# A graph attention layer: the last row block in two halves, and the block in front of it loaded in pairs of chunks

## The edit

Block 6 (S - 2) is loaded in pairs of chunks like blocks 1 to 5, no longer in single chunks. Block 7 (S - 1) is worked on in 64 half steps: first all 32 steps over its first four tiles (FRONT), then all 32 over its last four (BACK), with operands of half the size; `signs`, `pos` and `neg` hold eight half steps, `turned` two. Its loads come in the same order, 8 chunks of the front half, then 6 chunks and 4 half chunks of the back half. The sums of the front half are copied out and finished while the back half runs, with GpSimd doing aggregate, ratio and Newton steps; behind the last matmul only the four tiles of the back half are left. The result of block 7 is stored in two parts.

```diff
+        def last_at(kind, k):
+
+            bank = acc[:, AB * kind + (1 if k % HALF == HALF - 1 else k // HALF * 2)]
+            return bank[:, 0:GC] if k % HALF == HALF - 1 else bank[:, GC * (k % HALF):GC * (k % HALF + 1)]
+
+        def last_banks(g):
+
+            return [(1, HALF * g + HALF - 1, HALF * g + HALF), (2 * g, HALF * g, HALF * g + HALF - 1)]
+
+
+        STEPS = 2 * ND
+        FULL = (S - 1) * ND
+
+        def slot(u):
+
+            return u // 2 % 4, slice(ROWS // 2 * (u % 2), ROWS // 2 * (u % 2) + ROWS // 2)
+
+        def slot32(u):
+
+            return u // 2 % 4, slice(ROWS // 4 * (u % 2), ROWS // 4 * (u % 2) + ROWS // 4)
...
-            if s == S - 1:
-                return [(D * c, D) for c in range(CH - 1)] + [(ND - D, D // 2), (ND - D // 2, D // 2)]
-            if s == S - 2:
-                return [(D * c, D) for c in range(CH)]
             if s == 0:
                 return [(0, D), (D, D)] + [(2 * D * m, 2 * D) for m in range(1, CH // 2)]
             return [(2 * D * m, 2 * D) for m in range(CH // 2)]
 
+        LAST = [(0, D * c, D) for c in range(CH)] + [(1, D * c, D) for c in range(CH - 2)] \
+            + [(1, ND - 2 * D + D // 2 * i, D // 2) for i in range(4)]
...
+            def load_last(n):
+
+                g, d0, doubles = LAST[n]
+                if g == 0:
+                    pool.wait_ge(turned_done, (S - 2) * ND + d0 + doubles)
+                m, left, w = d0 // (2 * D), 2 * P * (d0 % (2 * D)), 2 * P * doubles
+                nc.gpsimd.dma_start(marks4[:, m, HALF * g:HALF * g + HALF, left:left + w],
+                                    adj_halves[S - 1, g, :, :, 2 * P * d0:2 * P * d0 + w]).then_inc(last_loaded[n], 16)
...
+                    if s == S - 2:
+                        load_last(c)
+                    else:
+                        for d0, doubles in pieces(s + 1):
+                            if (d0 + doubles - 1) // D == c:
+                                load(s + 1, d0, doubles)
+
+            for n in range(CH, len(LAST)):
+                load_last(n)
+            banks_out(S - 1)
+            aggregate(nc.gpsimd, link, S - 2).then_inc(agg_ready, 1)
+            pool.wait_ge(x_loaded[1], 16)
+            rows = block_rows(S - 1)[:, BACK]
+            nc.gpsimd.tensor_scalar(rows, rows, -1.0, None, ALU.add).then_inc(x_lowered, 1)
+            quotient(S - 2)
+            elu_and_x(S - 2)
+            finish(S - 2)
+
+            pool.wait_ge(front_out, 4)
+            aggregate(nc.gpsimd, link, S - 1, FRONT).then_inc(agg_ready, 1)
+            quotient(S - 1, FRONT)
+            elu_and_x(S - 1, FRONT)
+            finish(S - 1, FRONT)
...
+            def half_sign(u):
+
+                d, half = u % ND, ROWS // 2 * (u // ND)
+                act.wait_ge(edges_made, 2 * (FULL - 4 + u // 2) + 1 if u < 8 else 2 * (FULL + u - 8) + 1)
+                a, i = slot(u)
+                for c in range(2):
+                    nc.scalar.activation(signs8[:, a, i, c], f1row[:, (S - 1) % 2, half:half + ROWS // 2], ACT.Relu,
+                                         bias=f2huge[:, 2 * d + c:2 * d + c + 1], scale=HUGE, saturate=False) \
+                        .then_inc(signs_made, 1)
+
+            def take_front():
+
+                act.wait_ge(agg_ready, S - 1)
+                for kind, done, count in ((0, pos_done, S), (1, main_done, FULL + ND)):
+                    act.wait_ge(done, count)
+                    for b, k0, k1 in last_banks(0):
+                        copy(raw[:, kind, k0:k1], acc[:, AB * kind + b, 0:GC * (k1 - k0)].rearrange("p (k c) -> p k c", c=GC)) \
+                            .then_inc(front_out, 1)
+
+            act.wait_ge(f1row_taken, (S - 1) * 2)
+            for u in range(STEPS):
+                if u == 4:
+                    take_sums(S - 2)
+                if u == 22:
+                    exp_below(S - 2)
+                if u == ND + 3:
+                    take_front()
+                if u == ND + 12:
+                    rows_out(S - 2)
+                if u == ND + 20:
+                    act.wait_ge(below_ready, S)
+                    nc.scalar.activation(below[:, FRONT], below[:, FRONT], ACT.Exp).then_inc(exp_ready, 1)
+                half_sign(u)
...
+            def half_with_sign(u):
+
+                n, d, (a, i) = FULL + u, u % ND, slot32(u)
+                dve.wait_ge(turned_done, n + 1)
+                dve.wait_ge(signs_made, n * 2 + 2)
+                dve.wait_ge(main_done, FULL - 4 + u // 2 + 1 if u < 8 else n - 7)
+                nc.vector.tensor_tensor(pos32[:, a, i], turned32[:, u % 2, 0:ROWS // 4], signs32[:, a, i], ALU.bitwise_and) \
+                    .then_inc(edges_made, 1)
+
+            def half_without_sign(u, made):
+
+                a, i = slot32(u)
+                dve.wait_ge(edges_made, made * 2 + 1)
+                nc.vector.tensor_tensor(neg32[:, a, i], turned32[:, u % 2, 0:ROWS // 4], pos32[:, a, i], ALU.bitwise_xor) \
+                    .then_inc(edges_made, 1)
+
+            def half_look(u):
+
+                dve.wait_ge(seen_made, FULL + u + 1)
+                part = seen[:, ROWS // 4 * (u % 2):ROWS // 4 * (u % 2) + ROWS // 4]
+                nc.vector.tensor_tensor(part, turned32[:, u % 2, 0:ROWS // 4], part, ALU.bitwise_or).then_inc(seen_made, 1)
+
+            def last_block():
+
+                count = [0]
+
+                def in_chain(ins):
+                    count[0] += 1
+                    linked(var_chain, (S - 2) * 7 + count[0], ins)
+
+
+
+                AT = [(10, 14, 22, S - 2, ALL), (ND + 11, ND + 15, ND + 21, S - 1, FRONT)]
+                for u in range(STEPS - 2):
+                    half_with_sign(u)
+                    half_look(u)
+                    half_without_sign(u, FULL + u)
+                    for quotient_at, split_at, spread_at, s, tiles in AT:
+                        if u == quotient_at:
+                            dve.wait_ge(agg_ready, s + 1)
+                            nc.vector.reciprocal(recip[:, tiles], sums[:, 0, tiles, F:F1]).then_inc(recip_ready, 1)
+                        if u == split_at:
+                            dve.wait_ge(ratio_ready, s + 1)
+                            split(tiles)
+                        piece = u - spread_at
+                        if piece == 0:
+                            dve.wait_ge(y_ready, s + 1)
+                            dve.wait_ge(dev_free, s * 16)
+                        if 0 <= piece < 5:
+                            if piece:
+                                dve.wait_ge(var_chain, (S - 2) * 7 + count[0])
+                            if piece + 1 < 5:
+                                spread(in_chain, block_rows(s)[:, tiles], tiles)[piece]().then_inc(var_chain, 1)
+                                count[0] += 1
+                            else:
+                                spread(in_chain, block_rows(s)[:, tiles], tiles)[piece]().then_inc(seed_ready, 1)
+                assert count[0] == 14
...
+            for u in (STEPS - 2, STEPS - 1):
+                half_with_sign(u)
+                half_look(u)
+            dve.wait_ge(edges_made, 2 * (FULL + STEPS - 2) + 2)
+            for u in (STEPS - 2, STEPS - 1):
+                half_without_sign(u, FULL + STEPS - 2)
...
+            link(nc.vector.tensor_tensor(lows, raw[:, 1, BACK, 0:F1], raw[:, 1, BACK, F1:GC], ALU.add))
+            link(nc.vector.tensor_tensor(lows, lows, ab[:, 1, (S - 1) * T + HALF:S * T].to_broadcast([P, HALF, F1]), ALU.mult))
...
+            def half_turn(u):
+
+                g, d = u // ND, u % ND
+                for n, (of, d0, _) in enumerate(LAST):
+                    if (of, d0) == (g, d):
+                        pe.wait_ge(last_loaded[n], 16)
+                for i in range(HALF):
+                    last = nc.tensor.transpose(turned[:, u % 2, P * i:P * i + P],
+                                               words[:, d // D % CH // 2, HALF * g + i, pairs_of(d % (2 * D))], ident16[:])
+                last.then_inc(turned_done, 1)
...
+            def half_weighted(kind, made, u):
+
+                g, d = u // ND, u % ND
+                a, _ = slot(u)
+                done = []
+                for c in range(2):
+                    t = 2 * d + c
+                    for i in range(HALF):
+                        k = HALF * g + i
+                        at_head = d == 0 and c == 0 and i % (HALF - 1) == 0
+                        if at_head:
+
+                            if g and i:
+                                pe.wait_ge(front_out, 2 * kind + 1)
+                            else:
+                                pe.wait_ge((high_free, low_free)[kind], (S - 1) * AB + (1 if i else 2 * g) + 1)
+                        first = ROWS // 2 * (u % 2) + P * i
+                        last = nc.tensor.matmul(last_at(kind, k), made[:, a, first:first + P, c], parts[:, t, kind],
+                                                start=at_head, stop=True, skip_group_check=True)
```

(189 more changed lines are left out.)

10 lines of the change are left out of this document (3 added, 7 removed).

## The program it belongs to

```python
h = x @ W
f1, f2 = h @ a[:64, 0], h @ a[64:, 0]
e = leaky_relu(f1[:, None] + f2[None, :], 0.01)
e = where(adj > 0, e, -1e12)
out = layernorm(x + elu(softmax(e, axis=1) @ h))     # eps 1e-5, over the 64 features
```

## Baseline

| | |
|---|---|
| median of three runs | 682.22 us |
| the profiled execution | 682.59 us, span 680.8 us |
| PE busy | 618.9 us, 91% |
| ScalarE busy | 571.4 us, 84% |
| VectorE busy | 545.6 us, 80% |
| GpSimd busy | 251.4 us, 37% |
| HBM read | 270.57 MB, 401 GB/s over the span |
| software DMA queue | 67.11 MB written, 99.9% of 16 engines |
| mean granted TensorE clock | 0.983 |

### One profiled run, no edit

One profiled execution on the slowest core, in us unless ns is written; L12 is line 12 of the kernel. 1 busy time (PEld: TensorE's weight loads), 2 busy tenths in 40 slices (PEclk: granted clock), 3 DMA queues, 4 the chain that ended last, 5 costly groups with the idle time before them and its releaser, 6 DMA issues.

```text
span 680.8 us, 23324 instructions
## 1 busy us (share of the span) xinstructions
PE 618.9 (91%) x10472; PEld 613.1 (90%) x10472; DVE 545.6 (80%) x954; ACT 571.4 (84%) x597; POOL 251.4 (37%) x334
## 2 busy tenths in 40 slices
PE   5789988999989998999899999899999999999890
PEld 5689988999989998999899999899999999989890
DVE  4698777888858896788878898688987889788886
ACT  3699885999759995999869998599969999699941
POOL 4299941620242229712225202542135234511030
PEclk9899999999989999999899999999999999999996
DMA  9999999999999999999999999999999999999920
GB/s 172 108 108 109 109 109 108 108 109 108 119 109 108 109 109 119 108 109 110 109 118 108 109 109 116 111 109 109 108 117 108 107 107 113 112 107 107 95 34 18
DMA packets 49015, 72.87 MB, mean 107 GB/s; under 512 B 1808, under 2 KB 25360, under 8 KB 48912
## 3 DMA queue, kind: packets, MB, share of 16 engines
q0 software_dynamic: 44352, 67.11, 99.9%
q10 hardware_dynamic: 3248, 2.92, 1.5%
q1 hardware_dynamic: 1312, 1.31, 0.6%
HBM read 270.57 MB, written 2.10 MB: 401 GB/s over the span
## 4 chain that ended last, share of the span: by engine, by line
PE 71%; POOL 9%; DMA 8%; DVE 4%; ACT 3%; another core or an unknown queue 3%; issue 2%; ACTq 0%; DVEq 0%
PE acc L927 53%; PE turned L911 13%; DMA marks<-in_adj_dram 7%; POOL parts L270 2%; ACT signs L538 2%; POOL parts L266 2%; POOL sums L265 2%; PE acc L864 2%; PE acc L892 1%; PE acc L885 1%; DMA w_in<-in_L_gnn_W_dram 1%; POOL tree L420 1%; POOL tree L429 1%; POOL marks L388 1%
## 5 line engine op out<-in xcount | busy, mean ns | idle before, releaser
L538 ACT ACTIVATE signs<-f1row,f2huge 128x1024 fp8e4<-128x1024 f32 x512 | 541.4, 1147 | 15.4 <-DVE edges L672 12.1
L927 PE MATMUL acc<-parts,edges 128*128 128x130 f16 x8192 | 511.0, 221 | 6.4 <-DVE edges L672 3.3
L927 PEld LDWEIGHTS acc<-parts,edges 128*128 128x128 fp8e5 x8192 | 478.3, 98 | 8.0 <-DVE f1row L613 4.6
L672 DVE TENSOR_TENSOR edges<-turned,signs 128x512 int32<-128x512 int32 x256 | 176.8, 691 | 103.4 <-PE turned L911 94.5
L911 PE MATMUL turned<-ident,marks 128*128 128x128 bf16 x2048 | 156.4, 219 | 30.5 <-DMA marks<-in_adj_dram 28.2
L699 DVE TENSOR_TENSOR seen<-turned,seen 128x512 int32<-128x512 int32 x256 | 174.3, 681 | 0.0
L678 DVE TENSOR_TENSOR edges<-turned,edges 128x512 int32<-128x512 int32 x256 | 174.3, 681 | 0.0
L911 PEld LDWEIGHTS turned<-ident,marks 128*128 128x128 bf16 x2048 | 125.6, 98 | 34.0 <-DVE edges L678 17.6
L388 POOL DMA_DIRECT2D marks<-in_adj_dram x84 | 64.4, 770 | 240.8 <-PE turned L911 234.3
L503 ACT COPY raw<-acc 128x390 f32<-128x390 f32 (+1 forms) x48 | 18.4, 456 | 62.1 <-PE acc L927 61.3
L321 POOL TENSOR_TENSOR tiny<-tiny 128x8 f32<-128x8 f32 x21 | 4.2, 200 | 55.0 <-DVE tiny L316 53.9
(11 more groups left out here) (116 smaller groups left out, 197.1 us busy)
## 6 DMA issues: line engine op xcount, KB each, us to landing
marks<-in_adj_dram POOLq DMA_DIRECT2D x46, 1024.0 KB, 53.3
marks<-in_adj_dram POOLq DMA_DIRECT2D x34, 512.0 KB, 60.7
out_dram<-dev ACTq DMA_DIRECT2D x7, 256.0 KB, 10.1
x_all<-in_x_dram SPq DMA_DIRECT2D x1, 1024.0 KB, 5.7
x_all<-in_x_dram ACTq DMA_DIRECT2D x1, 1024.0 KB, 6.8
marks<-in_adj_dram POOLq DMA_DIRECT2D x4, 256.0 KB, 69.4
out_dram<-dev SPq DMA_DIRECT2D x1, 256.0 KB, 2.5
w_in<-in_L_gnn_W_dram ACTq DMA_DIRECT2D x2, 16.0 KB, 4.8
```

What stands on the lines that cost most here:

```text
L538: nc.scalar.activation(signs8[:, d % 4, :, c], f1row[:, side], ACT.Relu, bias=f2huge[:, 2 * d + c:2 * d + c + 1], scale=HUGE, saturate=Fal ...
L672: nc.vector.tensor_tensor(pos32[:, d % 4], turned32[:, d % 2], signs32[:, d % 4], ALU.bitwise_and) \
L927: last = nc.tensor.matmul(at(kind, k), made[:, d % 4, P * k:P * k + P, c], parts[:, t, kind], start=(d == 0 and c == 0 and k == k0), stop= ...
```

## Forecast, written ahead of the run

Loads were taken to set the pace before the last block, with VectorE almost without slack in its half steps. The terms +5.3 - 3.8 + 3.5 - 3.9 gave +1.1 us, 683.3 us, range 679.3 to 687.3.

## On the chip

The edit cost 0.69% of the run time.

The changed kernel takes 686.96 us (median of four runs, 686.85 to 687.18), before it takes 682.17 us in the same runs: a ratio of 1.0069 (95% interval 1.0057 to 1.0081), 4.8 us slower. The span of the profiled execution grew from 680.8 to 685.2 us.

A forecast was written before the change was run, and what follows sets the result against it.

The forecast's parts named there:

- the second one: Last block in halves: PE's waits for marks go away, -3.8 us, and stalls from chains of small work come, +3.5 us.
- Block 6 ends later: End of block 6: loaded in pairs, its pair 3 arrives at about 570, so it ends near 592.0, not 586.7: +5.3 us.
- The waits for marks in the last block go away: Last block: its data is ahead of use, so 3.8 us of PE waiting for marks vanish, -3.8 us.
- stalls of VectorE: Last block: almost no slack for two chains of small work, about 8 us together, with two turned buffers: +3.5 us.
- ScalarE's price of a half step: Last block's half steps: ScalarE's signs in halves estimated at 1.04 us for two.
- a dearer one as a risk: Last block: ScalarE's signs in halves may cost more than 1.04 us for two and starve PE, up to 687 us.
- The work behind the last matmul: Kernel's end: some twelve VectorE operations fall from 0.7 to 0.42 us, copies and first addition give 0.6 us: -3.9 us.

## Afterwards

### Why the prediction was right on the side and too low in size

Main cause: the kernel is 4.8 us slower because the two parts of the change meet. Loading block 6 in pairs of chunks makes that block end 4.8 us later, and the last block in halves has no slack in which to get this back, because ScalarE's sign instructions of half the length set its pace (shortened once more, to 256 columns, the same kernel took 683.13 us). With block 6 in single chunks again and the halves kept, the kernel took 682.23 us; with the pairs alone and the last block undivided, 682.61 us; the kernel before took 682.27 us beside these two. With both parts it took 686.96 us, against 682.17. Neither part costs anything that can be measured by itself.

The forecast was +1.1 us, the sum of the three steps below, and 4.8 us were measured, near the upper end of the stated range (687.3 us). The step that was mis-sized is the second one, the last block in halves, and in it the price of ScalarE's short instructions.

- Block 6 ends later, predicted +5.3 us: right in mechanism and size. A block's loads take 80.2 us; pair 3, the last of the four pairs, was predicted for about 570 us and its first turn began at 570.05. Block 6's sums were out 4.77 us later than before (5.46 us with the pairs alone). Half of a pair that is wanted now waits for the half that comes 10 us later.
- The waits for marks in the last block go away, predicted -3.8 us, and stalls of VectorE take their place, predicted +3.5 us, together about nothing: this is the step that was mis-sized, with +1.39 us measured. Both terms were too small, and that their errors (2.0 and 3.7 us) partly cancel is luck. The undivided block with its data at hand (the run with the pairs alone) took 71.2 us, so the waits that vanish were worth 5.8 us of 77.0; the 3.8 us of the prediction leave out the first wait of the block (0.39 us) and what each wait costs beyond its own length (some 0.16 us in the chain of waits). The halved block took 78.4 us, 7.2 us above the undivided one. And the limiter was first ScalarE, not VectorE: with the sign instructions of the half steps cut to 256 columns the block took 74.5 us, with VectorE's `seen` cut to 32 elements 78.2 us, with both 72.3 us.
- ScalarE's price of a half step was the mistaken number. The prediction took 1.04 us for the two sign instructions of 512 columns, half of the 2.08 us for two of 1024, and kept a dearer one as a risk. Halving the columns doesn't halve the time. Two stretches of back-to-back signs in the timeline of the changed kernel, with full and with half length:

```profile
567.38 5.32 ACT L607 ACTIVATE signs<-f1row,f2huge 128x1024 fp8e4<-128x1024 f32 x5
...
615.12 11.15 ACT L655 ACTIVATE signs<-f1row,f2huge 128x512 fp8e4<-128x512 f32 x18
```

  Less the length of the last instruction (1.146 and 0.738 us), one starts every 1.043 us and every 0.612 us. A half step's two cost 1.22 us, and TensorE needs 1.13 us for its 16 matmuls and 4 transposes; where ScalarE leads, the chain shows half steps of 0.91 + 0.32 = 1.23 us. The Trainium skill, "ScalarE: Activation LUTs", section "Rules for kernel authors", budgets about 0.3 us for an ACTIVATE and 0.83 ns for an element. By that, as an estimate, an instruction of 512 columns would be 0.72 us and one of 1024 columns 1.15 us long; the trace agrees (0.738 and 1.146 us), but back to back each costs about 0.1 us less, since they overlap.

  That ScalarE is busy without a break doesn't show by itself that it is the limit: from 593 to 653 us it was so in the undivided block with its data at hand too, and TensorE waited for nothing there. It is the cut that shows it: with the signs of 256 columns ScalarE was busy for 52.5 of the 75 us from 593 to 668, instead of for all of them, and the block became 3.9 us shorter.
- The work behind the last matmul, predicted -3.9 us: right for VectorE's own chain, which fell from 11.96 to 8.22 us, but the end came only 1.76 us nearer. (The prediction's term also holds the shorter copies; with them it is 2.26 us.) VectorE's closing look at `seen` used to be hidden behind the copies of the sums. Now the last copy ends 1.52 us after the look begins, where it ended 3.00 us after, and the look itself takes 2.69 us instead of 1.91: 0.95 us of the gain is lost there. Another 1.03 us is lost behind the last operation, until the end of the span. That part took 3.9 to 4.8 us in the five profiled kernels with the halved end and 3.80 and 3.85 us in the two with the undivided one; how much of the 1.03 us is scatter and how much belongs to the change stays open.

Why pairs cost nothing in the undivided kernel: its last block waited for its own chunks, which came about 10 us apart, so a start that was 5.46 us late only used up waits worth 5.8 us. The halves had removed that limit, by asking for the front half's data first (with the halves alone, TensorE waits for no load in the last block), and had put ScalarE in its place; there the late start goes through to the end: the block takes 78.41 us after an early start and 78.42 us after one 4.75 us later. Taken together with the shorter work at the end, the halves alone came out even at 682.23 us: 1.4 us lost in the block, 2 us gained behind it.

### What to carry to other kernels

Ask of a block with waits for data whether it would end earlier if its predecessor did, or whether the arrival of its last data sets the end; only in the second case is a delay in front of it free, up to what its waits are worth, and a change that removes the limit makes the delay cost its full price. When instructions are cut in half, price each engine by the distance between starts of back-to-back instructions at both lengths: here ScalarE with 92% of TensorE's time at full length (2.09 of 2.26 us) had 108% at half length (1.22 of 1.13). And look for the work that was hidden behind the operation that you shorten.

### What the hardware showed beyond that

After TensorE's wait of 2.29 us for pair 0 of block 6 its granted clock fell for some four microseconds. Windows of the changed kernel (window, length; for PE, PEld, DVE, ACT and POOL busy us and count; granted clock, DMA share, GB/s):

```profile
506.00:508.00 2.00, 2.00 (x39) 2.00 (x36) 1.63 (x4) 0.00 (x0) 1.33 (x2) 1.00 1.10 130
508.00:510.00 2.00, 0.18 (x4) 0.00 (x0) 0.29 (x1) 0.00 (x0) 0.22 (x1) 1.00 1.07 108
510.00:512.00 2.00, 1.53 (x23) 1.56 (x24) 0.89 (x2) 0.00 (x0) 0.00 (x0) 0.86 1.05 106
512.00:514.00 2.00, 2.00 (x21) 2.00 (x19) 1.00 (x2) 0.00 (x0) 0.00 (x0) 0.50 1.08 109
514.00:516.00 2.00, 2.00 (x31) 2.00 (x30) 1.00 (x2) 1.24 (x4) 0.00 (x0) 0.79 1.03 110
```

0.50 is the lower of the two levels, 1.2 GHz; 32 matmuls took 3.03 us there instead of 1.81. It cost nothing in the end: the changed kernel with VectorE's `seen` cut to 32 elements has no such row in its chain and finished block 6's sums at 592.84 us, against 592.65 here, because the arrival of pair 3 sets that point in both. At the same place the granted clock fell to 0.50 and 0.52 in the two other executions in which TensorE had been idle longest, 2.23 us with the pairs alone and 2.35 us with both cuts (`seen` and the signs); it stayed at 1.00 after 1.66 us with `seen` cut alone and after 2.16 us with the signs cut alone.

The closing operation over `seen` (128 x 256, L811) took 0.86 us, where the same operation took 0.42 us before. Now GpSimd's two operations on the sums run beside it (from 670.04 to 671.50 us); before, the second of them ran beside VectorE's first addition, which took 1.00 us where the next two took 0.70. But not every operation is longer beside GpSimd: before, the reduction of `odd` (L710) ran wholly beside GpSimd's first operation and took the same 0.42 us as after (L813), where GpSimd was done. That the two engines slow each other down in some operations is what these rows suggest; no run takes them apart.
